# A mixture-of-experts transformer layer on one core: TensorE's attention slots cut into two halves

## The chip, the core and the metric

The kernel runs on one core of a Trainium2 chip. Its engines run side by side and meet through semaphores: TensorE (PE, with its weight loads as PEld), VectorE (DVE), ScalarE (ACT), GpSimd (POOL) and SyncE (SP). TensorE writes its products into eight PSUM banks of 128 partitions by 512 fp32 columns, which VectorE and ScalarE read. The metric is the device time of one execution in microseconds (us).

## The reference, cut to what matters

For eight batches of 512 tokens and 128 channels: layer norm, attention with 16 heads of 8 channels, an output product, a residual sum, a second layer norm, a router that picks two of eight experts for each token, the experts (128 to 512 to 128), and a last residual sum. The part that the change touches is the attention and the small products of the router beside it:

```python
xw = jnp.einsum('bhtd,hde->bhte', x_h, w_att_val)
att = jnp.einsum('bhte,bhse->bhts', xw, x_h) / jnp.sqrt(jnp.asarray(d, x.dtype))
att = jax.nn.softmax(att, axis=-1)
...
o = jnp.einsum('bhts,bhsd->bhtd', att, vx)
...
return o @ out_w.T + out_b
...
logits = jax.nn.relu(x @ rw1 + rb1) @ rw2 + rb2
vals, ids = jax.lax.top_k(logits, K)
```

## The kernel before, in words

The heads are taken four at a time: a group G of four heads, four groups to a batch, 32 groups in all. A group has eight slots (j = 0 to 7). Every engine walks the same list of groups and slots in an order written out by hand; semaphore counts tie the engines together.

The scores of a group are computed twice. The *plain* product (L462, tokens on the partitions) is read by VectorE, which takes the maximum of each row (L927, `neg_max`). GpSimd writes the maxima into the queries' rows and a transposing DMA makes `qm` of them. The *transposed* product with the maxima taken off (`score`, L451) is read by ScalarE, whose exponential writes `probs` (L642). `plain_of` lets the plain products run about a group and a half ahead. Both have a contraction of 64 rows: two heads are stacked on the 128 partitions, head i = 0 on rows 0 to 63 and i = 1 on rows 64 to 127, and a slot holds two transposed and two plain products, bf16, 512 columns each.

Behind these four stands the slot's longer product. In odd slots it is `values` (L476): `probs` times the values, for four heads of 25 columns each, fp32, 512 columns, added up in the bank `acc` over two groups. In even slots it is at most one of the `small` products of the table `SMALL`: transposes of 128 by 128 (avT, oT, zT, yT), the query and value projection (qv, L510), the output product (out, L515), the router's hidden layer in four parts (hid, L520), its logits (logT, logit) and the ranks of the tokens (rank). Of 16 even slots of a batch, one has none.

Three PSUM banks go round among all that ScalarE reads, four among all that VectorE reads, in the order of `turns()`; a product waits until what stood in its bank three or four turns earlier has been read (`need` on `act_read` or `dve_read`). TensorE takes its waits in the order of the program.

After the last group the experts run as a stage of their own (L568 to L591).

Of the kernel before, what the change touches and what calls it, by code (L numbers as in the profile page):

```python
# [46 lines left out]
VSTEP = 25  # L47
UNITS = HG * TT
PAIRS = HG * TT // 2
ACT_BANKS, BANK_ACC, DVE_BANKS = 3, 3, 4  # L50
# [109 lines left out]
def build(nc, x, w_att, wv_w, wv_b, out_w, out_b, rw1, rb1, rw2, rb2, ew1, eb1, ew2, eb2, out):  # L160
# [7 lines left out]
    with ExitStack() as ctx:  # L168
# [12 lines left out]
        w_qv = sb("w_qv", [P, 2, C])  # L181
# [8 lines left out]
        rw1_s = sb("rw1_s", [P, HID])  # L190
# [84 lines left out]
        def dve_bank(name, i, part=0):  # L275
            return ps[:, BANK_ACC + 1 + DVE_TURN[name, i, part] % DVE_BANKS, :]
# [146 lines left out]
        def _(pe):  # L423
# [27 lines left out]
                pe.matmul(act_bank("exp", G, 2 * j + i), ks[G % 4][head, pair, st * P:(st + 1) * P],  # L451
                          qm[G % 2][head, pair, :], start=True, stop=True).then_inc(act_full, 1)

            def plain(X, u, i):

                pair, tt = u // TT, u % TT
                if u == 0 and i == 0:
                    pe.wait_ge(*landed(kT_in, X))
                    pe.wait_ge(*landed(qT_in, X))
                need(pe, dve_read, dve_turn("plain", X, 2 * u + i) - DVE_BANKS)  # L460
                head = slice(STACK * i, STACK * i + STACK)
                pe.matmul(dve_bank("plain", X, 2 * u + i), qs[X % 2][head, pair, tt * P:(tt + 1) * P],  # L462
                          ks[X % 4][head, pair, :], start=True, stop=True).then_inc(dve_full, 1)

            def values(G, st):


                n, b = G % 2, G // GB
                if st == 0:
                    if n == 0:  # L470
                        need(pe, av_out, G // 2)
                    pe.wait_ge(act_read, act_turn("qv", G // GB, 1))
                pe.wait_ge(act_read, act_turn("exp", G, HG * st + HG - 1))
                for h in range(HG):
                    at = VSTEP * (HG * (G % GB) + h) + 16 * (1 - n)
                    mm = pe.matmul(acc[32 * h:32 * h + VSTEP, :], va[b % 3][:, st, at:at + VSTEP], probs[:, st, h, :],  # L476
                                   start=(n == 0 and st == 0), stop=(n == 1 and st == TT - 1))
                mm.then_inc(av_part, 1)

            def token_transposes(bank, tile):  # L480
                for tt in range(TT):
                    mm = pe.transpose(bank[:, tt * P:(tt + 1) * P], tile(tt), ident[:, :])  # L482
                return mm

            def small(name, reader, i, part):
                if reader == "act":
                    need(pe, act_read, act_turn(name, i, part) - ACT_BANKS)
                    bank = act_bank(name, i, part)
                else:
                    need(pe, dve_read, dve_turn(name, i, part) - DVE_BANKS)  # L490
                    bank = dve_bank(name, i, part)
                if name == "avT":
                    pe.wait_ge(av_out, i + 1)
                    mm = token_transposes(bank, lambda tt: av[:, tt * P:(tt + 1) * P])
                elif name == "oT":
                    pe.wait_ge(dve_read, dve_turn("avT", GB // 2 * i + GB // 2 - 1))
                    mm = token_transposes(bank, lambda tt: o_tok[:, tt, :, :].rearrange("p h d -> p (h d)"))
                elif name == "zT":
                    for tt in range(TT):
                        pe.wait_ge(z_done, TT * i + tt + 1)  # L500
                        mm = pe.transpose(bank[:, tt * P:(tt + 1) * P], z[i % 2][:, tt, :], ident[:, :])  # L501
                elif name == "yT":
                    for tt in range(TT):
                        pe.wait_ge(y_norm, TT * i + tt + 1)
                        mm = pe.transpose(bank[:, tt * P:(tt + 1) * P], rec[i % RECS][:, tt, 0, 0:C], ident[:, :])
                elif name == "qv":
                    pe.wait_ge(act_read, act_turn("zT", i))
                    for n in range(2):
                        tt = 2 * part + n
                        mm = pe.matmul(bank[:, n * 2 * C:(n + 1) * 2 * C], zT[:, tt * P:(tt + 1) * P],  # L510
                                       w_qv[:, :, :].rearrange("p a c -> p (a c)"), start=True, stop=True)
                elif name == "out":
                    pe.wait_ge(act_read, act_turn("oT", i))
                    for tt in range(TT):
                        mm = pe.matmul(bank[:, tt * C:(tt + 1) * C], oT[:, tt * P:(tt + 1) * P], w_out[:, :],  # L515
                                       start=True, stop=True)
                elif name == "hid":
                    pe.wait_ge(loaded, 16 * 3)
                    pe.wait_ge(act_read, act_turn("yT", i))
                    mm = pe.matmul(bank, rw1_s[:, part * P:(part + 1) * P], yT[:, :], start=True, stop=True)  # L520
                elif name == "logT":
                    pe.wait_ge(act_read, act_turn("hid", i, HC - 1))
                    for c in range(HC):
                        mm = pe.matmul(bank[32 * c:32 * c + 32, :], rw2_s[:, c, :], hid[:, c, :],  # L524
                                       start=True, stop=True)
                elif name == "logit":
                    pe.wait_ge(act_read, act_turn("logT", i))
                    for tt in range(TT):
                        mm = pe.matmul(bank[:, tt * NE:(tt + 1) * NE], logT[:, tt * P:(tt + 1) * P],  # L529
                                       picker[:, :], start=True, stop=True)  # L530
                elif name == "rank":
                    pe.wait_ge(mask_done, i + 1)
                    for tt in range(TT):
                        pe.matmul(bank[:, 0:TT * NE], before[:, :],
                                  mask[:, tt:tt + 1, :].broadcast_to([P, TT, NE]), start=(tt == 0), stop=False)
                    for tt in range(TT - 1):
                        pe.matmul(bank[:, (tt + 1) * NE:TT * NE], identb[:, :],
                                  mask[:, tt:tt + 1, :].broadcast_to([P, TT - 1 - tt, NE]),
                                  start=False, stop=(tt == TT - 2))
                    for tt in range(TT):  # L540
                        mm = pe.matmul(bank[:, TT * NE:(TT + 1) * NE], onesb[:, :], mask[:, tt, :],
                                       start=(tt == 0), stop=(tt == TT - 1))
                mm.then_inc(act_full if reader == "act" else dve_full, 1)

            for G in range(FIRST, LAST):
                for j in range(SLOTS):
                    X, u = plain_of(G, j)
                    if (G, j) == (-5, 5):
                        raw_weights()
                    if (G, j) == (-3, 6):  # L550
                        raw_biases()
                    for i in range(2):
                        if live(G, NG):
                            score(G, j, i)
                        if live(X, NG):
                            plain(X, u, i)
                    if j == 1 and live(G - 1, NG):
                        values(G - 1, TT - 1)
                    elif j % 2 and j > 1 and live(G, NG):
                        values(G, (j - 3) // 2)  # L560
                    for use in small_uses(G, j):
                        small(*use)

            def rows_T(e, r):
                pe.wait_ge(rl_in[r], 16 * (half(e) + 1))
# [150 lines left out]
        def _(v):  # L716
# [204 lines left out]
            def maximum(X, u):  # L921
                pair, tt = u // TT, u % TT
                if u == 0:
                    need(v, m_done, X - 1)
                for i in range(2):
                    v.wait_ge(dve_full, dve_turn("plain", X, 2 * u + i))
                    v.tensor_reduce(neg_max[X % 2][:, pair, tt, i, :], dve_bank("plain", X, 2 * u + i), AXIS.X,  # L927
                                    ALU.max, negate=True).then_inc(dve_read, 1)

            def side_work(G, j):  # L930
# [400 lines left out]
```

## Time and profile before

| | us |
|---|---|
| median of three runs | 553.81 (552.23 to 554.02) |
| the profiled execution | 554.34 |
| its span | 552.6 |

In the profile a line such as L476 stands for the kernel's line; `64*128 64x512` is a product with 64 rows by 128 columns of weights and 64 rows by 512 columns that stream; xN is how often. In a timeline, neighbouring instructions of one line are merged: the first number is the start of the first, the second the time until the last ends. A matmul's own duration includes its latency, so the step from start to start tells how long TensorE was taken up.

### The profile page before, as it was taken

The numbers are of one execution on the slowest core, as the hardware profiler recorded it, in microseconds if no ns is written. First come the engines' busy times: TensorE is split into PE (matmuls) and PEld (weight loads), VectorE is DVE, ScalarE is ACT, GpSimd is POOL, SyncE is SP. The second block draws the span as 40 slices with busy tenths as digits, with TensorE's granted clock in tenths as the row PEclk, the third lists the DMA queues.
The fourth block names the chain that finished last, engine by engine and source line by source line (L and its number), as shares of the span: only waits on it lengthen the run. The fifth ranks groups of instructions, "written<-read, shape, count | busy, mean of one in ns | idle before, by whom it ended". The sixth has DMA issues, their size and how long they took to land.

```text
span 552.6 us, 9668 instructions
## 1 busy us (share of the span) xinstructions
PE 483.2 (87%) x2975; PEld 171.2 (31%) x2975; DVE 422.3 (76%) x997; ACT 342.4 (62%) x666; POOL 331.6 (60%) x761
## 2 busy tenths in 40 slices
PE   3599999999999999999999999999998624999920
PEld 2132223222322332232233223223222312677720
DVE  6899899988998999899989989998941430344453
ACT  2028877888888888878787887887796111222100
POOL 5965444545385658858885885787375574254540
PEclk9559999999999999999999999999999575999975
DMA  7346656456554454362533444264110002245258
GB/s 207 59 76 120 107 140 115 95 117 116 124 102 99 105 103 96 72 90 43 96 62 58 67 77 83 37 104 59 19 25 3 5 4 59 84 122 145 63 187 301
DMA packets 127915, 50.39 MB, mean 91 GB/s; under 512 B 105850, under 2 KB 120012, under 8 KB 127864
## 3 DMA queue, kind: packets, MB, share of 16 engines
q1 hardware_dynamic: 123064, 44.82, 38.9%
q0 software_dynamic: 3072, 2.52, 1.6%
q10 hardware_dynamic: 1728, 2.43, 1.2%
q8 instruction: 24, 0.39, 0.3%
q14 instruction: 27, 0.22, 0.1%
HBM read 13.64 MB, written 14.78 MB: 51 GB/s over the span
## 4 chain that ended last, share of the span: by engine, by line
PE 75%; DMA 6%; DVE 5%; POOL 4%; issue 4%; ACT 3%; SPq 2%; POOLq 0%; ACTq 0%; DVEq 0%
PE ps L476 20%; PE ps L451 16%; PE ps L462 11%; PE ps L577 6%; PE ps L591 5%; PE ps L520 5%; PE ps L510 3%; ACT probs L642 3%; PE ps L482 2%; POOL dispatched_rows L1251 2%; DVE neg_max L927 2%; PE ps L515 2%; DMA qm<-qa 1%; DMA probs<-expert_rows 1%; PE ps L524 1%
## 5 line engine op out<-in xcount | busy, mean ns | idle before, releaser
L927 DVE TENSOR_REDUCE neg_max<-ps 128x1 f32<-128x512 f32 x512 | 322.6, 681 | 30.3 <-PE ps L462 28.7
L642 ACT ACTIVATE probs<-ps 128x512 f32<-128x512 f32 x512 | 275.1, 600 | 57.9 <-PE ps L451 57.5
L476 PE MATMUL ps<-probs,va 128*25 128x512 f32 x1024 | 135.6, 602 | 0.1
L462 PE MATMUL ps<-ks,qs 64*128 64x512 bf16 x512 | 128.9, 390 | 0.6 <-DVE neg_max L927 0.5
L451 PE MATMUL ps<-qm,ks 64*128 64x512 bf16 x512 | 124.8, 387 | 4.5 <-ACT probs L642 1.7
L451 PEld LDWEIGHTS ps<-qm,ks 64*128 64x128 bf16 x512 | 32.2, 92 | 176.7 <-ACT probs L642 143.9
L1251 POOL DMA_INDIRECT dispatched_rows<-rec,slot x56 | 56.0, 1000 | 17.5 <-issue 15.7
L1132 POOL TENSOR_SCALAR qa<-neg_max 128x16 bf16<-128x16 f32 x32 | 8.4, 263 | 82.0 <-DVE neg_max L927 81.9
L1295 POOL DMA_INDIRECT expert_rows<-q,meta x32 | 31.3, 979 | 37.2 <-DVE q L995 31.4
L462 PEld LDWEIGHTS ps<-ks,qs 64*128 64x128 bf16 x512 | 35.7, 96 | 20.9 <-DVE neg_max L927 13.3
L520 PE MATMUL ps<-yT,rw_s 128*128 128x512 f32 x64 | 37.8, 683 | 0.8 <-ACT yT L676 0.8
L476 PEld LDWEIGHTS ps<-probs,va 128*25 128x25 f32 x1024 | 18.6, 102 | 49.3 <-issue 25.2
L577 PE MATMUL ps<-xT,w 128*128 128x512 f32 x64 | 31.6, 637 | 1.5 <-ACT xT L700 0.8
L591 PEld LDWEIGHTS ps<-w,hT 128*128 128x128 f32 x256 | 29.8, 192 | 5.1 <-issue 5.1
L591 PE MATMUL ps<-w,hT 128*128 128x128 f32 x256 | 29.9, 275 | 0.9 <-DVE hT L981 0.9
L676 ACT ACTIVATE hid<-ps,b_hid 128x512 f32<-128x512 f32 x32 | 22.0, 689 | 8.6 <-PE ps L520 7.0
L700 ACT ACTIVATE xT<-ps 128x512 f32<-128x512 f32 x8 | 4.8, 597 | 36.3 <-PE ps L568 36.3
L991 DVE TENSOR_TENSOR yb<-ps,b 128x256 f32<-128x256 f32 x14 | 5.9, 424 | 26.5 <-PE ps L591 26.5
L704 ACT ACTIVATE hT<-ps,b_hid 128x512 f32<-128x512 f32 x16 | 11.0, 687 | 17.6 <-PE ps L577 16.9
L676 ACT ACTIVATE zT<-ps 128x512 f32<-128x512 f32 x8 | 4.8, 602 | 26.0 <-PE ps L501 26.0
L510 PE MATMUL ps<-w_qv,zT 128*128 128x256 f32 x64 | 20.3, 448 | 0.6 <-ACT w_out L630 0.6
L835 DVE TENSOR_TENSOR logits<-ps,rb_row 128x32 f32<-128x32 f32 x8 | 1.5, 183 | 25.1 <-PE ps L529 25.1
(158 smaller groups left out, 550.1 us busy)
## 6 DMA issues: line engine op xcount, KB each, us to landing
expert_rows<-blank SPq DMA_DIRECT2D x16, 256.0 KB, 2.9
w<-in_L_ffn_ew_dram SPq DMA_DIRECT2D x16, 256.0 KB, 3.1
probs<-expert_rows SPq DMA_DIRECT2D x16, 256.0 KB, 5.3
dispatched_rows<-blank SPq DMA_DIRECT2D x4, 520.0 KB, 3.1
rec_l<-dispatched_rows SPq DMA_DIRECT2D x8, 260.0 KB, 3.8
x_all<-in_L_attn_x_dram SPq DMA_DIRECT2D x8, 256.0 KB, 4.4
out_dram<-probs ACTq DMA_DIRECT2D x8, 256.0 KB, 4.7
dispatched_rows<-rec,slot POOLq DMA_INDIRECT x64, 2.2
```

What stands on the lines that cost most here:

```text
L451: pe.matmul(act_bank("exp", G, 2 * j + i), ks[G % 4][head, pair, st * P:(st + 1) * P], qm[G % 2][head, pair, :], start=True, stop=True).th ...
L462: pe.matmul(dve_bank("plain", X, 2 * u + i), qs[X % 2][head, pair, tt * P:(tt + 1) * P], ks[X % 4][head, pair, :], start=True, stop=True). ...
L476: mm = pe.matmul(acc[32 * h:32 * h + VSTEP, :], va[b % 3][:, st, at:at + VSTEP], probs[:, st, h, :], start=(n == 0 and st == 0), stop=(n = ...
L510: mm = pe.matmul(bank[:, n * 2 * C:(n + 1) * 2 * C], zT[:, tt * P:(tt + 1) * P], w_qv[:, :, :].rearrange("p a c -> p (a c)"), start=True, ...
L520: mm = pe.matmul(bank, rw1_s[:, part * P:(part + 1) * P], yT[:, :], start=True, stop=True)
L577: pe.matmul(ps[:, 2 + c, :], w1[r][:, c * P:(c + 1) * P], xT[r][:, :], start=True, stop=True).then_inc(h_full, 1)
L591: mm = pe.matmul(into, hT[r][:, c, n * P:(n + 1) * P], w2[r][:, c, :], start=(c == 0), stop=(c == HC - 1))
L642: act.activation(probs[:, st, 2 * pair + i, :], act_bank("exp", G, 2 * j + i), ACT.Exp, scale=SCALE).then_inc(act_read, 1)
L676: act.activation(dst, src, func, bias=bias).then_inc(act_read, 1)
L927: v.tensor_reduce(neg_max[X % 2][:, pair, tt, i, :], dve_bank("plain", X, 2 * u + i), AXIS.X, ALU.max, negate=True).then_inc(dve_read, 1)
L1251: pool.indirect_dma_start(out=rec_d, out_offset=bass.IndirectOffsetOnAxis(ap=slot[k % RECS][:, c, tt, :].bitcast(U32), axis=0), in_=rec[k ...
L1295: pool.indirect_dma_start(out=y_d, out_offset=bass.IndirectOffsetOnAxis(ap=meta[r][:, n, 1:2].bitcast(U32), axis=0), in_=y[r][:, n, :], in ...
```

## The change

Each slot is done as two halves, n = 0 and n = 1. A half has one transposed product of head n, one plain product of head 1 - n, and half of the slot's longer product. For `values`, hid and logT a half is 256 of the 512 columns; for the transposes, out and logit two of the four token tiles; for qv one of the two tiles. The rank product stays whole, in the second half. A small product waits for its bank in the first half and signals in the second; the readers and the banks' order stay as they were, but VectorE takes the maxima of the two heads in the other order.

```diff
-            def plain(X, u, i):
+            def plain(X, u, n):
...
-                pair, tt = u // TT, u % TT
-                if u == 0 and i == 0:
+                pair, tt, i = u // TT, u % TT, 1 - n
+                if u == 0 and n == 0:
...
-            def values(G, st):
+            def values(G, st, part):
...
                 n, b = G % 2, G // GB
-                if st == 0:
+                cols = slice(T // 2 * part, T // 2 * (part + 1))
+                if st == 0 and part == 0:
...
-                    mm = pe.matmul(acc[32 * h:32 * h + VSTEP, :], va[b % 3][:, st, at:at + VSTEP], probs[:, st, h, :],
-                                   start=(n == 0 and st == 0), stop=(n == 1 and st == TT - 1))
-                mm.then_inc(av_part, 1)
...
+                    mm = pe.matmul(acc[32 * h:32 * h + VSTEP, cols], va[b % 3][:, st, at:at + VSTEP],
+                                   probs[:, st, h, cols],
+                                   start=(n == 0 and st == 0 and part == 0),
+                                   stop=(n == 1 and st == TT - 1 and part == 1))
+                if part == 1:
+                    mm.then_inc(av_part, 1)
...
-            def small(name, reader, i, part):
+            def small(name, reader, i, part, n):
+
                 if reader == "act":
-                    need(pe, act_read, act_turn(name, i, part) - ACT_BANKS)
+                    if n == 0:
+                        need(pe, act_read, act_turn(name, i, part) - ACT_BANKS)
                     bank = act_bank(name, i, part)
...
+                tiles = range(TT // 2 * n, TT // 2 * (n + 1))
+                cols = slice(T // 2 * n, T // 2 * (n + 1))
...
-                mm.then_inc(act_full if reader == "act" else dve_full, 1)
+                if n == 1:
+                    mm.then_inc(act_full if reader == "act" else dve_full, 1)
...
-                    for i in range(2):
+                    for n in range(2):
                         if live(G, NG):
-                            score(G, j, i)
+                            score(G, j, n)
                         if live(X, NG):
-                            plain(X, u, i)
-                    if j == 1 and live(G - 1, NG):
-                        values(G - 1, TT - 1)
-                    elif j % 2 and j > 1 and live(G, NG):
-                        values(G, (j - 3) // 2)
-                    for use in small_uses(G, j):
-                        small(*use)
+                            plain(X, u, n)
+                        if j == 1 and live(G - 1, NG):
+                            values(G - 1, TT - 1, n)
+                        elif j % 2 and j > 1 and live(G, NG):
+                            values(G, (j - 3) // 2, n)
+                        for name, reader, i, part in small_uses(G, j):
+                            small(name, reader, i, part, n)
```

TensorE's order in the second batch, a slot with `values` and then one with a part of the hidden layer, before:

```order
L451 MATMUL ps<-qm,ks 128x512
L462 MATMUL ps<-ks,qs 128x512
L451 MATMUL ps<-qm,ks 128x512
L462 MATMUL ps<-ks,qs 128x512
L476 MATMUL ps<-probs,va 25x512 x4
L451 MATMUL ps<-qm,ks 128x512
L462 MATMUL ps<-ks,qs 128x512
L451 MATMUL ps<-qm,ks 128x512
L462 MATMUL ps<-ks,qs 128x512
L520 MATMUL ps<-yT,rw_s 128x512
```

And the same two slots after; L477 is now `values` and L528 the hidden layer:

```order
L451 MATMUL ps<-qm,ks 128x512
L462 MATMUL ps<-ks,qs 128x512
L477 MATMUL ps<-probs,va 25x256 x4
L451 MATMUL ps<-qm,ks 128x512
L462 MATMUL ps<-ks,qs 128x512
L477 MATMUL ps<-probs,va 25x256 x4
L451 MATMUL ps<-qm,ks 128x512
L462 MATMUL ps<-ks,qs 128x512
L528 MATMUL ps<-yT,rw_s 128x256
L451 MATMUL ps<-qm,ks 128x512
L462 MATMUL ps<-ks,qs 128x512
L528 MATMUL ps<-yT,rw_s 128x256
```

Where a slot had one group of four products and one longer product, it has two groups of two and two shorter ones.

The second place on TensorE is the slot with the transposes of the attention's output (`o_tok`) near the end of a group, with what stands around it. The waits are in brackets: act_read for a bank that ScalarE has read, dve_read for one that VectorE has. Before:

```order
L476 MATMUL ps<-probs,va 25x512 x3
L451 MATMUL ps<-qm,ks 128x512 [waits act_read]
L462 MATMUL ps<-ks,qs 128x512 [waits dve_read]
L451 MATMUL ps<-qm,ks 128x512 [waits act_read]
L462 MATMUL ps<-ks,qs 128x512 [waits dve_read]
L482 MATMUL ps<-ident,o_tok 128x128 [waits dve_read,act_read]
L482 MATMUL ps<-ident,o_tok 128x128 x3
```

And the same place after, where L486 is now the transposes:

```order
L477 MATMUL ps<-probs,va 25x256 x3
L451 MATMUL ps<-qm,ks 128x512 [waits act_read]
L462 MATMUL ps<-ks,qs 128x512 [waits dve_read]
L486 MATMUL ps<-ident,o_tok 128x128 [waits dve_read,act_read]
L486 MATMUL ps<-ident,o_tok 128x128
L451 MATMUL ps<-qm,ks 128x512 [waits act_read]
L462 MATMUL ps<-ks,qs 128x512 [waits dve_read]
L486 MATMUL ps<-ident,o_tok 128x128 [waits dve_read]
L486 MATMUL ps<-ident,o_tok 128x128
```

The wait for the transposes' bank (act_read) stands ahead of the slot's second score; before, it stood behind it.

## Rows read from the trace of the kernel before

**Rows 1.** The page's first part: busy time, share of the span, instructions.

```profile
PE 483.2 (87%) x2975; PEld 171.2 (31%) x2975; DVE 422.3 (76%) x997; ACT 342.4 (62%) x666; POOL 331.6 (60%) x761
```

**Rows 2.** Busy time by stretch: stretch, length, each engine, TensorE's granted clock, DMA.

```profile
38.83:82.92 44.09, 42.75 (x266) 10.74 (x263) 41.04 (x69) 35.73 (x72) 21.27 (x57) 0.99 0.55 115
82.92:131.23 48.31, 47.84 (x312) 13.24 (x309) 43.20 (x80) 40.25 (x78) 24.86 (x64) 1.00 0.57 110
131.23:180.54 49.31, 49.05 (x331) 14.37 (x328) 44.96 (x99) 40.52 (x81) 26.71 (x73) 1.00 0.52 107
...
328.22:377.20 48.98, 48.05 (x323) 13.83 (x319) 45.32 (x99) 39.44 (x78) 35.35 (x87) 1.00 0.38 67
377.20:424.50 47.30, 46.49 (x300) 13.20 (x296) 29.25 (x71) 38.82 (x76) 25.63 (x62) 1.00 0.20 30
```

**Rows 3.** Timeline of TensorE: start us, us, instruction, count.

```profile
201.56 0.39 PE L451 MATMUL ps<-qm,ks 64*128 64x512 bf16 x2
201.79 0.38 PE L462 MATMUL ps<-ks,qs 64*128 64x512 bf16 x2
202.10 1.13 PE L510 MATMUL ps<-w_qv,zT 128*128 128x256 f32 x4
203.16 0.41 PE L451 MATMUL ps<-qm,ks 64*128 64x512 bf16 x2
...
203.72 1.06 PE L476 MATMUL ps<-probs,va 128*25 128x512 f32 x8
204.71 0.39 PE L451 MATMUL ps<-qm,ks 64*128 64x512 bf16 x2
204.93 0.38 PE L462 MATMUL ps<-ks,qs 64*128 64x512 bf16 x2
205.25 0.66 PE L505 MATMUL ps<-ident,rec 128*128 128x128 f32 x4
205.84 0.39 PE L451 MATMUL ps<-qm,ks 64*128 64x512 bf16 x1
206.07 0.38 PE L462 MATMUL ps<-ks,qs 64*128 64x512 bf16 x1
206.33 0.39 PE L451 MATMUL ps<-qm,ks 64*128 64x512 bf16 x1
206.56 0.38 PE L462 MATMUL ps<-ks,qs 64*128 64x512 bf16 x1
206.86 1.06 PE L476 MATMUL ps<-probs,va 128*25 128x512 f32 x8
207.85 0.39 PE L451 MATMUL ps<-qm,ks 64*128 64x512 bf16 x2
...
208.39 1.13 PE L520 MATMUL ps<-yT,rw_s 128*128 128x512 f32 x2
209.45 0.56 PE L451 MATMUL ps<-qm,ks 64*128 64x512 bf16 x2
```

**Rows 4.** TensorE's timeline in three short windows inside the qv product.

```profile
202.42 0.38 PE L510 MATMUL ps<-w_qv,zT 128*128 128x256 f32 x1
...
202.42 0.59 PE L510 MATMUL ps<-w_qv,zT 128*128 128x256 f32 x2
...
202.63 0.59 PE L510 MATMUL ps<-w_qv,zT 128*128 128x256 f32 x2
```

**Rows 5.** Waits of TensorE's weight loads, 50 to 410 us: in total, times, longest.

```profile
PEld ps L451 <- ACT probs L642: 133.6, 224, 0.8
```

**Rows 6.** Timeline of ScalarE and of VectorE in the stretch of rows 3.

```profile
205.19 1.08 ACT L642 ACTIVATE probs<-ps 128x512 f32<-128x512 f32 x2 [0.21 <-PE ps L451]
206.16 0.60 ACT L676 ACTIVATE yT<-ps 128x512 f32<-128x512 f32 x1
...
206.64 1.28 DVE L927 TENSOR_REDUCE neg_max<-ps 128x1 f32<-128x512 f32 x2
```

More of the change, by code:

```diff
@@ L452, in score @@
                           qm[G % 2][head, pair, :], start=True, stop=True).then_inc(act_full, 1)
-            def plain(X, u, i):
-                pair, tt = u // TT, u % TT
-                if u == 0 and i == 0:
+            def plain(X, u, n):
+                pair, tt, i = u // TT, u % TT, 1 - n
+                if u == 0 and n == 0:
                     pe.wait_ge(*landed(kT_in, X))
                     pe.wait_ge(*landed(qT_in, X))
-                need(pe, dve_read, dve_turn("plain", X, 2 * u + i) - DVE_BANKS)
+                need(pe, dve_read, dve_turn("plain", X, 2 * u + n) - DVE_BANKS)
                 head = slice(STACK * i, STACK * i + STACK)
-                pe.matmul(dve_bank("plain", X, 2 * u + i), qs[X % 2][head, pair, tt * P:(tt + 1) * P],
+                pe.matmul(dve_bank("plain", X, 2 * u + n), qs[X % 2][head, pair, tt * P:(tt + 1) * P],
                           ks[X % 4][head, pair, :], start=True, stop=True).then_inc(dve_full, 1)
-            def values(G, st):
+            def values(G, st, part):
                 n, b = G % 2, G // GB
-                if st == 0:
+                cols = slice(T // 2 * part, T // 2 * (part + 1))
+                if st == 0 and part == 0:
                     if n == 0:
@@ L475, in values @@
                     at = VSTEP * (HG * (G % GB) + h) + 16 * (1 - n)
-                    mm = pe.matmul(acc[32 * h:32 * h + VSTEP, :], va[b % 3][:, st, at:at + VSTEP], probs[:, st, h, :],
-                                   start=(n == 0 and st == 0), stop=(n == 1 and st == TT - 1))
-                mm.then_inc(av_part, 1)
-            def token_transposes(bank, tile):
-                for tt in range(TT):
+                    mm = pe.matmul(acc[32 * h:32 * h + VSTEP, cols], va[b % 3][:, st, at:at + VSTEP],
+                                   probs[:, st, h, cols],
+                                   start=(n == 0 and st == 0 and part == 0),
+                                   stop=(n == 1 and st == TT - 1 and part == 1))
@@ L482, in token_transposes @@
+                if part == 1:
+                    mm.then_inc(av_part, 1)
+            def token_transposes(bank, tile, tiles):
+                for tt in tiles:
                     mm = pe.transpose(bank[:, tt * P:(tt + 1) * P], tile(tt), ident[:, :])
                 return mm
-            def small(name, reader, i, part):
+            def small(name, reader, i, part, n):
                 if reader == "act":
-                    need(pe, act_read, act_turn(name, i, part) - ACT_BANKS)
+                    if n == 0:
+                        need(pe, act_read, act_turn(name, i, part) - ACT_BANKS)
@@ L488, in small @@
                     bank = act_bank(name, i, part)
                 else:
-                    need(pe, dve_read, dve_turn(name, i, part) - DVE_BANKS)
+                    if n == 0:
+                        need(pe, dve_read, dve_turn(name, i, part) - DVE_BANKS)
                     bank = dve_bank(name, i, part)
+                tiles = range(TT // 2 * n, TT // 2 * (n + 1))
+                cols = slice(T // 2 * n, T // 2 * (n + 1))
                 if name == "avT":
                     pe.wait_ge(av_out, i + 1)
-                    mm = token_transposes(bank, lambda tt: av[:, tt * P:(tt + 1) * P])
+                    mm = token_transposes(bank, lambda tt: av[:, tt * P:(tt + 1) * P], tiles)
@@ L495, in small @@
                 elif name == "oT":
                     pe.wait_ge(dve_read, dve_turn("avT", GB // 2 * i + GB // 2 - 1))
-                    mm = token_transposes(bank, lambda tt: o_tok[:, tt, :, :].rearrange("p h d -> p (h d)"))
+                    mm = token_transposes(bank, lambda tt: o_tok[:, tt, :, :].rearrange("p h d -> p (h d)"), tiles)
                 elif name == "zT":
-                    for tt in range(TT):
+                    for tt in tiles:
                         pe.wait_ge(z_done, TT * i + tt + 1)
@@ L502, in small @@
                 elif name == "yT":
-                    for tt in range(TT):
+                    for tt in tiles:
                         pe.wait_ge(y_norm, TT * i + tt + 1)
@@ L507, in small @@
                     pe.wait_ge(act_read, act_turn("zT", i))
[L508 to L511, printed above, removed]
+                    tt = 2 * part + n
+                    mm = pe.matmul(bank[:, n * 2 * C:(n + 1) * 2 * C], zT[:, tt * P:(tt + 1) * P],
+                                   w_qv[:, :, :].rearrange("p a c -> p (a c)"), start=True, stop=True)
                 elif name == "out":
                     pe.wait_ge(act_read, act_turn("oT", i))
-                    for tt in range(TT):
+                    for tt in tiles:
                         mm = pe.matmul(bank[:, tt * C:(tt + 1) * C], oT[:, tt * P:(tt + 1) * P], w_out[:, :],
@@ L519, in small @@
                     pe.wait_ge(act_read, act_turn("yT", i))
-                    mm = pe.matmul(bank, rw1_s[:, part * P:(part + 1) * P], yT[:, :], start=True, stop=True)
+                    mm = pe.matmul(bank[:, cols], rw1_s[:, part * P:(part + 1) * P], yT[:, cols], start=True, stop=True)
                 elif name == "logT":
@@ L523, in small @@
                     for c in range(HC):
-                        mm = pe.matmul(bank[32 * c:32 * c + 32, :], rw2_s[:, c, :], hid[:, c, :],
+                        mm = pe.matmul(bank[32 * c:32 * c + 32, cols], rw2_s[:, c, :], hid[:, c, cols],
                                        start=True, stop=True)
@@ L527, in small @@
                     pe.wait_ge(act_read, act_turn("logT", i))
-                    for tt in range(TT):
+                    for tt in tiles:
                         mm = pe.matmul(bank[:, tt * NE:(tt + 1) * NE], logT[:, tt * P:(tt + 1) * P],
                                        picker[:, :], start=True, stop=True)
-                elif name == "rank":
+                elif name == "rank" and n == 1:
                     pe.wait_ge(mask_done, i + 1)
@@ L924, in maximum @@
                     need(v, m_done, X - 1)
-                for i in range(2):
-                    v.wait_ge(dve_full, dve_turn("plain", X, 2 * u + i))
-                    v.tensor_reduce(neg_max[X % 2][:, pair, tt, i, :], dve_bank("plain", X, 2 * u + i), AXIS.X,
+                for n in range(2):
+                    v.wait_ge(dve_full, dve_turn("plain", X, 2 * u + n))
+                    v.tensor_reduce(neg_max[X % 2][:, pair, tt, 1 - n, :], dve_bank("plain", X, 2 * u + n), AXIS.X,
                                     ALU.max, negate=True).then_inc(dve_read, 1)
```

## The prediction

> **What bounds the kernel now.** I read the page's first part, then the stretches by batch, then TensorE's timeline of some slots, then the activation and vector engines in the same stretch.
>
> TensorE is busy for 87% of the span, VectorE 76%, ScalarE 62% [rows 1]. A mean over stages says little here, so the span is cut where the first score of every fourth group of heads starts, which is one batch. In the full batches (the one from 131.23 stands for four, which end at 328.22, so 49.25 us each) TensorE is busy for 49.05 of that one's 49.31 us, VectorE for 44.96, ScalarE for 40.52 [rows 2], at the full granted clock of 2.4 GHz (1.00). But a matmul record holds its latency too, so busy TensorE isn't TensorE without waits. That is read from start to start [rows 3]. A slot with nothing to wait for: both scores (L451 x2) at 201.56, both plain products (L462 x2) at 201.79, the long product at 202.10, the next slot at 203.16. So 0.23 us, 0.31 us, then 1.06 us of the long product.
>
> Two things in these rows decide the case. First, the scores of the two heads already start together, and so do the plain products, though the program has a plain product between the scores: four products take two streams of 0.23, not four. The Trainium skill says otherwise (TensorE: Matmul & The Clock Gate, Part 3, "The mechanism"): matmuls start and end in program order. By that, the order of now would need three streams a slot; the trace disagrees, with 0.23 + 0.31 from the first score to the long product.
>
> Second, going over from the 64-row products to a 128-row one and back costs time. From the plain products to the long product is 0.31 where a stream is 0.23: 0.08 more. And a long product takes more than its columns: of four products of 256 columns in fp32 the second starts at 202.42, the third at 202.63, and the fourth 0.21 later (0.59 less 0.38) [rows 4]; at 0.215 each, 1024 columns stream in 0.86, but L510 and L520 take 1.06 and L476 0.99; 512 columns (L505) take 0.59 against 0.43. The fixed part is thus 0.20, 0.13 and 0.16. The skill's TensorEngine Tiling (Array Packing), Key Properties, says that a change of tiling mode drains TensorE; the trace agrees, with 0.08 in and 0.13 to 0.20 out. That speaks against this change.
>
> What is left is waiting. After a short slot the second score waits for a bank: at 205.84 and 206.33 the scores start one by one, and that slot takes 2.01 instead of 1.53 [rows 3]. Weight loads of L451 wait for ScalarE's probabilities 224 times [rows 5], most of it under other work.
>
> How much is waiting in a full batch? It has 16 slots with L476 at 0.23 + 0.31 + 0.99 = 1.53, six with L510 or L520 at 1.60, five of transposes at 1.13, three others (out, logT, logit) taken between 1.53 and 1.63, one rank slot taken as a transpose slot, and an empty one at two streams, 0.45: 24.5 + 9.6 + 5.65 + 4.7 + 1.13 + 0.45 = 46.0. Measured 49.25, so 3.2 of waits.
>
> **The change, part by part.**
>
> *The pairing of different heads.* A score of rows 0 to 63 now stands beside a plain product of rows 64 to 127. They can run together as two scores do now, so each half of a slot has one stream and the slot two, as before. Gain in an undisturbed slot: nothing. Where the scores now start one by one, four streams become two; that gain is in the waits below, since it is a wait that parts them.
>
> *The halves.* Each slot gets a second switch in and a second fixed part: 0.08 + 0.13 = 0.21 for L476, 0.08 + 0.20 = 0.28 for L510 and L520, 0.08 + 0.16 = 0.24 for transposes. The trace has no product of 256 columns in two passes; the L505 row, 512 columns at 0.59, is the nearest to one half of L520 (0.43 + 0.20 = 0.63), so the step of the estimate is small. From below: a straight line through 0.59 and 1.06 puts the fixed part at 0.12, so 0.20 a split. Per full batch: 16 x 0.21 + 6 x 0.28 + 5 x 0.24 + 3 x 0.25 = 7.0. The rank slot isn't split. This work is on the path, as TensorE has no other in these slots; it is hidden only where TensorE waits now. A batch without waits is then 53.0, against VectorE's 45 and ScalarE's 41 of work: TensorE alone is the bound.
>
> *Waits that go.* In a slot of 1.74 (1.53 + 0.21), the scores come 0.87 apart, and ScalarE takes 1.08 for two [rows 6]. The bank three turns back is then long read. I let all waits go where no slot is empty.
>
> *A wait that is added.* The first half of a small product read by ScalarE asks for its bank before the slot's second score is issued, so the previous slot's second score must be read by then. Queued behind it on TensorE are that second score, a plain product and the second half; ScalarE and VectorE wait for these. The previous second score started 0.31 + 0.56 before the slot and the small product comes 0.31 into it, 1.18 in all; the score lands 0.39 after its start [rows 3] and ScalarE takes 0.60 for one [rows 6], so it is read at 0.99. Slack 0.19: cost nothing, and if a copy stands in front of it (0.60, the yT row), up to 0.4 in that slot. VectorE's order swaps two heads of equal cost: nothing. No DMA is issued at another place in its queue.
>
> *Where a wait stays.* An empty slot and the L476 slot after it come to 0.45 + 1.74 = 2.19, but VectorE takes 1.29 for two maxima [rows 6], 2.58 for four: 0.4 stays per empty slot. There are one in each full batch, three each in the second and the seventh, four in the eighth: about 14, so 5.4 us.
>
> **The sum, batch by batch.**
> - Batches three to six: 53.0 against 49.25, +3.75 each, +15.0.
> - The second (48.31 [rows 2]; logit and rank missing, so 44.2 without waits, +6.75 of splits = 50.95): +2.6.
> - The seventh (48.98; a transpose and a qv slot missing, 44.2 + 6.5 = 50.7): +1.7.
> - The first (44.09): few small products; 15 x 1.53 + 2 x 1.60 + 2 x 1.13 + 13 x 0.45 = 34.3, +4.2 = 38.5, under VectorE's 41.04. Nothing.
> - The eighth (47.30): its last two groups have no plain products, so today's slot has one stream and the split adds a whole 0.31 and the fixed part. Without waits 19.4 + 20.9 = 40.3; splits 2.7 + 7.1; 50.1: +2.8.
>
> Together +22.1, and the 5.4 that stays: +27.5. Before and after this stretch TensorE has no scores and hardly anything changes. The profiled execution took 554.3 (552.6 of span and 1.8 around it), the median of the runs is 553.8, half a microsecond under it; on the median that gives **581 us**.
>
> **The rivals.**
> - *Waits stay.* The splits are paid and the waits too: batches two to eight hold 13.0 + 4.1 + 4.8 + 7.0 = 28.9 of them. If all stay, 554 + 22.1 + 28.9 = 605; half of them, 591. For it: the added wait. Against it: its slack, and TensorE slower than both readers.
> - *Program order (faster).* If TensorE starts products in program order wherever the records hide it, the new order saves one stream in each of some 240 slots, 55 us, more than the splits cost. VectorE's 45 a batch would then be the bound, some 3.5 less per batch in batches two to seven: about 532. For it the rule named above alone; against it the x2 rows, and 0.54 from first score to long product.
> - *The switches are covered (faster).* The fixed parts may fall into time in which TensorE waited. The splits cost 51 in all (4 x 7.0 + 6.75 + 6.5 + 9.8) and the waits that can go are 23.5, so it decides from a split price under 46% of mine, about 0.11. At nothing it gives 530. Against it: the intervals of 0.31, 0.99 and 1.06 are the same in slots that wait and slots that don't.
> - *The pair doesn't run together.* If a plain product mostly waits for VectorE when its score is ready, each half has two streams: 0.46 for some 220 slots, up to 680. Against it: four banks, and VectorE with 45 of 53.
>
> **How the numbers follow.** Forecast 0.81; waits mostly stay (593 to 605) 0.07; program order 0.03; switches covered 0.03; no measurable change, between these, 0.02; a small slowdown under the range 0.02; no concurrency 0.02. Lower end: the split at 0.20 throughout takes 8 us off and the empty slots' 5 go too: 569. Upper end: half of the waits stay, and two for the rest: 593. About 0.3% is what a measurement of this kernel can tell from no change. Faster 0.06, same 0.02, slower 0.92.
>
> **What would show it.** In the trace of after: a full batch of 53 us, with VectorE still near 45; a score and a plain product starting within 0.02 of each other; 0.31 to each half and 0.56 from a half of L476 to the next score; few slots with longer steps; the first batch at 44. If a full batch is under 50, the price of a split is wrong; if over 55, the waits stayed.

## The result, and the profile after

The changed kernel takes 580.62 us (four runs, 578.90 to 581.78) against 553.85 before: ratio 1.0488, 95% interval 1.0455 to 1.0521. It is slower by 27 us; the forecast was 581. The profiled execution took 580.4 us, with a span of 578.6.

The page's first part after, which answers to [rows 1]:

```profile
PE 512.8 (89%) x4127; PEld 206.5 (36%) x4127; DVE 432.8 (75%) x997; ACT 364.2 (63%) x666; POOL 330.7 (57%) x761
```

TensorE has 1152 more product records (2975 to 4127), as an fp32 product such as values is two of them; the readers have the same number of instructions. Stretches by batch after, cut at the first score of every fourth group as in [rows 2], with the same columns:

```profile
39.67:81.16 41.49, 41.07 (x388) 12.30 (x384) 39.80 (x68) 36.22 (x72) 20.72 (x56) 1.00 0.60 122
81.16:133.00 51.84, 51.82 (x456) 17.50 (x453) 45.57 (x81) 43.26 (x79) 25.22 (x66) 1.00 0.58 103
133.00:186.73 53.73, 53.56 (x475) 19.06 (x472) 47.16 (x99) 43.81 (x81) 26.64 (x73) 1.00 0.46 99
...
348.00:400.03 52.03, 51.86 (x467) 18.09 (x464) 46.83 (x99) 42.32 (x78) 35.50 (x88) 1.00 0.44 64
400.03:451.91 51.88, 51.57 (x454) 18.01 (x450) 28.76 (x71) 41.67 (x77) 25.40 (x60) 1.00 0.15 28
```

The four full batches end at 348.00, so 53.75 each against 49.25. VectorE's busy time in a full batch rises from 44.96 to 47.16 with the same work: one maximum lasts 0.68 before and 0.69 after, but the records of neighbouring ones overlap less.

By batch the span moves by -2.6, +3.5, +18.0 for the four, +3.1 and +4.6; the part ahead of the first score is 0.8 longer (39.67 against 38.83), the part after the scores 1.4 shorter (126.7 against 128.1). Together 26.0, the whole difference of the spans.

TensorE's timeline after (start, us, instruction, count): the second half of a values slot, the first half of a qv slot, then the first scores of a values slot and of the transposes behind it, as in [rows 3]:

```profile
208.38 0.39 PE L451 MATMUL ps<-qm,ks 64*128 64x512 bf16 x1
208.38 0.39 PE L462 MATMUL ps<-ks,qs 64*128 64x512 bf16 x1
208.69 0.63 PE L477 MATMUL ps<-probs,va 128*25 128x256 f32 x8
209.26 0.39 PE L451 MATMUL ps<-qm,ks 64*128 64x512 bf16 x1
209.26 0.39 PE L462 MATMUL ps<-ks,qs 64*128 64x512 bf16 x1
209.66 0.70 PE L518 MATMUL ps<-w_qv,zT 128*128 128x256 f32 x2
...
211.24 0.39 PE L451 MATMUL ps<-qm,ks 64*128 64x512 bf16 x1
...
213.01 0.39 PE L451 MATMUL ps<-qm,ks 64*128 64x512 bf16 x1
```

Score and plain product of a half start together (208.38 and 208.38). Then 0.31 to the half of values and 0.57 to the next score. The values slot from 211.24 to 213.01 takes 1.77, where one without a wait took 1.53.

The table below is worked out from the traces: the time from the first score of a slot to the first score of the next, medians over groups 8 to 25, sorted by the slot's longer product. The kernels P, V and S are described in the next section.

| slot | before | P: pairs alone | V: and values cut | S: and small cut | after |
|---|---|---|---|---|---|
| values, after a long small product | 1.53 to 1.61 | 1.53 | 1.77 | 1.53 | 1.77 |
| values, after transposes | 2.01 | 1.80 | 1.77 | 1.70 | 1.77 |
| values, after the ranks | 2.01 | 1.80 | 1.77 | 1.80 | 1.77 |
| values, after an empty slot | 2.22 | 2.16 | 1.92 | 2.01 | 1.76 |
| transposes | 1.14 | 1.13 | 1.14 | 1.38 | 1.38 |
| hid | 1.60 | 1.59 | 1.59 | 1.90 | 1.90 |
| qv | 1.60 | 1.60 | 1.60 | 1.90 | 1.90 and 1.98 |
| out, logT, logit | 1.63, 1.54, 1.53 | 1.64, 1.53, 1.53 | 1.64, 1.53, 1.53 | 1.97, 1.78, 1.73 | 1.93, 1.78, 1.73 |
| empty | 0.44 | 0.44 | 0.44 | 0.44 | 0.44 |

Before, the waits stood in the values slots behind short slots (2.01 and 2.22). After, the values slots take the same, so these waits are gone, and every slot that is cut is dearer by 0.20 (logit) to 0.31 (hid) than it was without a wait. With the rank slot, which stays whole at 1.14, the slots of a full batch add up to 53.7 of its 53.75, so hardly anything but TensorE's own time is left in it.

### The profile page after: what moved, and what is told of

It reads as the page before. It is cut to its first block, busy times and chain, and to the rows that moved or that the text cites. A ratio compares the mean times of both kernels' runs of the same rounds, so it can differ in the third digit from the quotient of the medians.

```text
span 578.6 us, 12004 instructions
## 1 busy us (share of the span) xinstructions
PE 512.8 (89%) x4127; PEld 206.5 (36%) x4127; DVE 432.8 (75%) x997; ACT 364.2 (63%) x666; POOL 330.7 (57%) x761
## 4 chain that ended last, share of the span: by engine, by line
PE 84%; DMA 4%; issue 3%; POOL 3%; DVE 3%; SPq 1%; ACT 1%; POOLq 0%; ACTq 0%; DVEq 0%
PE ps L451 26%; PE ps L477 25%; PE ps L528 6%; PE ps L586 5%; PE ps L600 5%; PE ps L462 4%; PE ps L518 3%; PE ps L486 3%; PE ps L523 2%; POOL dispatched_rows L1260 2%; PE ps L532 1%; PE ps L537 1%; DMA x_all<-in_L_attn_x_dram 1%; ACT probs L651 1%; DMA expert_rows<-q,meta 1%
## 5 line engine op out<-in xcount | busy, mean ns | idle before, releaser
L936 DVE TENSOR_REDUCE neg_max<-ps 128x1 f32<-128x512 f32 x512 | 333.9, 686 | 41.6 <-PE ps L462 38.1
L651 ACT ACTIVATE probs<-ps 128x512 f32<-128x512 f32 x512 | 295.7, 599 | 67.9 <-PE ps L451 63.3
L462 PE MATMUL ps<-ks,qs 64*128 64x512 bf16 x512 | 193.1, 399 | 0.4 <-DVE neg_max L936 0.4
L451 PE MATMUL ps<-qm,ks 64*128 64x512 bf16 x512 | 188.8, 386 | 1.4 <-ACT probs L651 1.0
L477 PE MATMUL ps<-probs,va 128*25 128x256 f32 x2048 | 161.9, 388 | 0.2
L451 PEld LDWEIGHTS ps<-qm,ks 64*128 64x128 bf16 x512 | 45.7, 93 | 159.8 <-issue 84.1
L477 PEld LDWEIGHTS ps<-probs,va 128*25 128x25 f32 x2048 | 37.4, 102 | 61.3 <-issue 33.2
L462 PEld LDWEIGHTS ps<-ks,qs 64*128 64x128 bf16 x512 | 45.4, 93 | 15.2 <-DVE neg_max L936 12.8
L528 PE MATMUL ps<-yT,rw_s 128*128 128x256 f32 x128 | 44.7, 443 | 0.8 <-ACT yT L685 0.8
L528 PEld LDWEIGHTS ps<-yT,rw_s 128*128 128x128 f32 x128 | 21.0, 199 | 14.8 <-ACT probs L651 6.5
```

The costliest lines, as they stand in the source:

```text
L462: pe.matmul(dve_bank("plain", X, 2 * u + n), qs[X % 2][head, pair, tt * P:(tt + 1) * P], ks[X % 4][head, pair, :], start=True, stop=True). ...
L477: mm = pe.matmul(acc[32 * h:32 * h + VSTEP, cols], va[b % 3][:, st, at:at + VSTEP], probs[:, st, h, cols], start=(n == 0 and st == 0 and p ...
L528: mm = pe.matmul(bank[:, cols], rw1_s[:, part * P:(part + 1) * P], yT[:, cols], start=True, stop=True)
L651: act.activation(probs[:, st, 2 * pair + i, :], act_bank("exp", G, 2 * j + i), ACT.Exp, scale=SCALE).then_inc(act_read, 1)
L936: v.tensor_reduce(neg_max[X % 2][:, pair, tt, 1 - n, :], dve_bank("plain", X, 2 * u + n), AXIS.X, ALU.max, negate=True).then_inc(dve_read, 1)
```

## The experiments

All times are medians of runs beside runs of the kernel before on the same chip, which took 552.9 to 553.6.

**The pairs alone (P).** The loop of the change with the longer product whole and last:

```diff
                     for n in range(2):
                         if live(G, NG):
                             score(G, j, n)
                         if live(X, NG):
                             plain(X, u, n)
-                        if j == 1 and live(G - 1, NG):
-                            values(G - 1, TT - 1, n)
...
+                    if j == 1 and live(G - 1, NG):
+                        values(G - 1, TT - 1)
...
```

> The new pairs (score of one head, plain product of the other), but the longer product whole and behind both pairs. Theory (each extra change between the 64-row pairs and the 128-row product costs 0.08 us in and a fixed part of 0.13 to 0.20 out): no extra change, so nothing of the 27 us is left, and where a score waits for its bank three streams stand in place of four; some 64 such slots at up to 0.23 each: 540 to 554, about 547. Rival A (the cost sits in the small products' earlier bank wait): about 554, as before, since that wait is where it was. Rival B (the halved products themselves are dearer): about 554 too.

Measured 542.44 us, ratio 0.9792 (0.9757 to 0.9827), in the theory's range and under the 554 of both rivals. It is faster than the kernel before. TensorE's timeline, a values slot that waits, and then one that doesn't:

```profile
199.47 0.39 PE L451 MATMUL ps<-qm,ks 64*128 64x512 bf16 x1
199.47 0.39 PE L462 MATMUL ps<-ks,qs 64*128 64x512 bf16 x1
199.95 0.39 PE L451 MATMUL ps<-qm,ks 64*128 64x512 bf16 x1
199.96 0.39 PE L462 MATMUL ps<-ks,qs 64*128 64x512 bf16 x1
200.27 1.06 PE L476 MATMUL ps<-probs,va 128*25 128x512 f32 x8
...
205.51 0.39 PE L451 MATMUL ps<-qm,ks 64*128 64x512 bf16 x1
205.51 0.60 PE L462 MATMUL ps<-ks,qs 64*128 64x512 bf16 x2
205.74 0.38 PE L451 MATMUL ps<-qm,ks 64*128 64x512 bf16 x1
206.05 1.06 PE L476 MATMUL ps<-probs,va 128*25 128x512 f32 x8
207.04 0.39 PE L451 MATMUL ps<-qm,ks 64*128 64x512 bf16 x1
```

Without a wait the second score stands 0.23 behind the first and beside the other plain product, and the slot stays at 1.53 (205.51 to 207.04). Where it waits, it still comes 0.48 behind the first (0.49 in [rows 3]), but its plain product runs beside it, so the long product follows the first score by 0.80 and not by 1.02. Over the stretch a values slot after transposes fell from 2.01 to 1.80. The expectation put three streams in place of four; the trace shows two, with a wait of 0.26 between them. The first three batches, as in [rows 2]:

```profile
38.77:80.47 41.70, 37.84 (x266) 10.05 (x263) 40.23 (x68) 35.63 (x72) 21.00 (x57) 0.98 0.55 121
80.47:127.06 46.59, 45.18 (x312) 12.52 (x309) 43.35 (x81) 40.26 (x79) 24.92 (x65) 1.00 0.53 114
127.06:174.70 47.64, 46.91 (x331) 14.11 (x328) 44.91 (x99) 40.50 (x81) 26.59 (x73) 1.00 0.56 111
```

They stood at 44.09, 48.31 and 49.31. So the pairing gains 11 us, and the halves, from 542.44 to 580.62, cost 38.

**Only values cut (V).** P, with `values(..., n)` inside the loop over n, the small products whole and last.

> Only the values products are halved and spread; the small products are whole, behind the second pair. Theory: 128 splits of 0.21, some 28 us, less the waits that they cover: 555 to 568, about 562, and each half of values 0.56 from its start to the next score. Rival A (earlier bank wait of the small products): no faster or slower than the kernel with the pairs alone. Rival B (halves dearer in themselves): as the theory.

Measured 553.43 us, ratio 1.0000 (0.9982 to 1.0018), just under the range: 11 us over P. Each cut costs 0.24 (1.53 to 1.77), more than the 0.21 expected, but it costs only where there was no wait: behind transposes 1.80 becomes 1.77, behind an empty slot 2.16 becomes 1.92. The timeline of such a slot:

```profile
202.99 0.39 PE L451 MATMUL ps<-qm,ks 64*128 64x512 bf16 x1
203.00 0.39 PE L462 MATMUL ps<-ks,qs 64*128 64x512 bf16 x1
203.31 0.63 PE L477 MATMUL ps<-probs,va 128*25 128x256 f32 x8
203.88 0.39 PE L451 MATMUL ps<-qm,ks 64*128 64x512 bf16 x1
```

**Only the small products cut (S).** P, with `small(name, reader, i, part, n)` inside the loop, and values whole and last.

> Only the small products are halved and spread, with their bank wait ahead of the second score; values is whole. Theory: some 13 splits a batch at 0.24 to 0.28, 22 us in all, less the waits that they cover: 558 to 571, about 564. Rival A (that wait is the cost): all of it, 578 to 582, with TensorE waiting for act_read in front of the first halves. Rival B: as the theory.

Measured 567.67 us, ratio 1.0252 (1.0220 to 1.0283): 25 us over P, in the theory's range and not in rival A's. Transposes go from 1.13 to 1.38 and hid from 1.59 to 1.90. That goes also for out (1.64 to 1.97), logT and logit (1.53 to 1.78 and 1.73). The two parts add up: 11 + 25 = 36 of the 38.

**Cut, but not spread.** The same halves, one behind the other:

```diff
                         if live(X, NG):
                             plain(X, u, n)
+                    for n in range(2):
                         if j == 1 and live(G - 1, NG):
```

> All longer products cut in two as in the change, but the two halves stand one behind the other, after both pairs: the same instructions as the change, without the extra change of mode between them. Theory: as the kernel with the pairs alone, up to 5 us over it for heads that start a little apart twice: 545 to 556. Rival A (earlier bank wait): as before, about 554. Rival B (the halves themselves are dearer, with weights loaded twice): about 581.

Measured 544.42 us, ratio 0.9834 (0.9794 to 0.9874). Every instruction of the change is in it, and it is 36 us faster. Only the place of the halves differs, and with it that of the small products' wait for their bank, so only about 2 of the 38 us are in cutting the products and loading their weights twice.

**The earlier wait alone.** This leaves rival A a chance. P, with that wait ahead of the second pair:

```diff
                     for n in range(2):
+                        if n == 1:
+                            for name, reader, i, part in small_uses(G, j):
+                                if reader == "act":
+                                    need(pe, act_read, act_turn(name, i, part) - ACT_BANKS)
+                                else:
+                                    need(pe, dve_read, dve_turn(name, i, part) - DVE_BANKS)
```

> The kernel with the pairs alone (542.4), but the small product's wait for its bank stands ahead of the slot's second pair, as in the change; no product is cut. Theory (that wait has slack or costs little): 541 to 547. Rival A (the earlier wait holds up the second score and is what the halved small products cost): toward 568.

Measured 546.34 us, ratio 0.9893 (0.9864 to 0.9923). The earlier wait costs 4 us in this kernel (6 by the ratios, as the two ran on different chips), not 25.

**A change of mode.** A product's mode is here whether it takes all 128 rows or half of them. P, with a tiny product between the pairs, of 128 rows in the one kernel and 64 in its twin:

```diff
+                if i == 1:
+                    pe.matmul(act_bank("exp", G, 2 * j + i)[:, 0:NE], ident[0:P, :], ident[0:P, 0:NE],
+                              start=True, stop=True)
```

(The twin has `ident[STACK:P, :]` and `ident[STACK:P, 0:NE]`.)

> The kernel with the pairs alone, and in each slot, between the two pairs, one added tiny product of 128 rows by 128 columns of weights with 8 columns that stream, fp32, into the bank that the second score overwrites: work that the output does not need. Theory (changing between 64 and 128 rows is what costs): 0.09 in and some 0.19 out (as the logit products have it) in 256 slots, 72 us, less some 15 that waits cover: 590 to 605. Rival B (the number and size of the products cost, not the change of mode): as its twin with 64 rows.

> The twin: the same tiny product with 64 rows of weights, on the rows of the second score, so that nothing changes mode between the pairs; also work that the output does not need. Theory: its weight load, 0.11 at most, in 256 slots, part of it under the other rows' stream: 545 to 565, and 30 to 50 us under its twin. Rival B: as its twin.

With 128 rows 625.78 us, ratio 1.1322 (1.1298 to 1.1346); with 64 rows 569.73, ratio 1.0303 (1.0282 to 1.0324). The first is 21 us over its range, the second 5 over, and they lie 56 apart where 30 to 50 was expected. TensorE's timeline with 128 rows:

```profile
202.89 0.39 PE L454 MATMUL ps<-qm,ks 64*128 64x512 bf16 x1
202.90 0.39 PE L465 MATMUL ps<-ks,qs 64*128 64x512 bf16 x1
203.21 0.39 PE L452 MATMUL ps<-ident 128*128 128x8 f32 x2
203.53 0.39 PE L454 MATMUL ps<-qm,ks 64*128 64x512 bf16 x1
```

and with 64 rows:

```profile
201.86 0.39 PE L454 MATMUL ps<-qm,ks 64*128 64x512 bf16 x1
201.86 0.60 PE L465 MATMUL ps<-ks,qs 64*128 64x512 bf16 x2
202.09 0.28 PE L452 MATMUL ps<-ident 64*128 64x8 f32 x2
202.23 0.37 PE L454 MATMUL ps<-qm,ks 64*128 64x512 bf16 x1
```

L452 is the tiny product, in two passes (x2); the expectation had counted its weight load once. From the first score to the second is 0.64 with 128 rows, 0.37 with 64, and 0.23 in P: the tiny product adds 0.41 and 0.14. The 0.27 between them is the price of going over to 128 rows and back, and in time it is 56 us over 256 slots: 0.22 each, as the twin still waits behind short slots, where its values slots take 1.90 and those of the other 1.95 (without a wait 1.66 and 1.95). It lies among what the change pays (0.20 to 0.31 a slot). The twins differ in the rows alone, but that brings two things with it: with 64 rows the other plain product runs beside the tiny one (the second of L465 x2), and the tiny one's weights are loaded ahead (from 201.87, where those of 128 rows load from 203.21, with the product itself). How the price divides among them isn't shown. The Trainium skill (TensorEngine Tiling (Array Packing), Tiling Modes, Key Properties) says that changing the tiling mode drains TensorE, and changing only the tile doesn't; these two kernels agree, with 0.41 and 0.14.

**Whole values between the pairs.** P, with `values` whole after the first pair: the scores are spread out as in the change, with no change of mode more than before.

> The kernel with the pairs alone (542.4), but values stands whole between the two pairs of its slot: as many changes of mode as before, the scores of odd slots spread out as in the change, those of the next slot right behind. Theory (only the number of mode changes is dear): no change of mode more, so 540 to 552; over 542 as far as four scores in a row meet three banks. Rival A' (what costs is the spreading of the scores over the slot): toward 554 or more.

Measured 558.88 us, ratio 1.0099 (1.0070 to 1.0127), outside the theory's range and in that of rival A': by the theory alone the number of mode changes should have decided. TensorE's timeline, from a values slot's second pair on:

```profile
205.40 0.39 PE L451 MATMUL ps<-qm,ks 64*128 64x512 bf16 x1
205.40 0.60 PE L462 MATMUL ps<-ks,qs 64*128 64x512 bf16 x2
205.63 0.59 PE L451 MATMUL ps<-qm,ks 64*128 64x512 bf16 x2
205.84 0.38 PE L462 MATMUL ps<-ks,qs 64*128 64x512 bf16 x1
206.47 1.12 PE L520 MATMUL ps<-yT,rw_s 128*128 128x512 f32 x2 [0.25 <-ACT probs L645]
```

A values slot takes 1.54 (median) now, also behind short slots, but three scores stand 0.2 apart (205.40, 205.63, 205.84), and the hidden layer's product waits for its bank: 0.63 from the last plain product where 0.31 would do. So a hid slot takes 1.90. The waits weren't removed, they moved to the even slots. Where the scores stand among three banks is a second price beside the mode changes. The change itself hardly pays it: its values slots take 1.77 whatever stands ahead of them.

**The other uses of these findings.** The plain product ahead of its score:

> The kernel with the pairs alone, with the plain product ahead of its score in each pair, so that a waiting score no longer holds up the plain product behind it. Theory (the wait that is left ends with the score's bank, and the long product waits for the second score in any case): 539 to 544. Rival (the held-up plain products starve VectorE): 530 to 537.

543.62 us, ratio 0.9824 (0.9794 to 0.9855): as P, in the theory's range. That a held-up plain product starves VectorE finds no support.

A fourth bank for ScalarE, three for VectorE (`ACT_BANKS, BANK_ACC, DVE_BANKS = 4, 4, 3`):

> The kernel with the pairs alone, with four banks for what ScalarE reads and three for VectorE. Theory (the waits left are the second score's for a bank, 0.27 in each values slot after transposes or ranks and 0.6 after an empty slot, some 15 us in all): 528 to 538, unless VectorE's three banks take it back. Rival (VectorE with 45 us a batch is already the bound): 542 or more.

547.71 us, ratio 0.9898 (0.9865 to 0.9931), in the rival's range. One wait between 130 and 330 us (total, times, longest), in P and then here, and a values slot of this kernel behind transposes:

```profile
PEld ps L462 <- DVE neg_max L927: 1.6, 5, 0.4
PEld ps L462 <- DVE neg_max L927: 14.0, 33, 0.8
```

```profile
210.60 0.39 PE L451 MATMUL ps<-qm,ks 64*128 64x512 bf16 x1
210.68 0.39 PE L462 MATMUL ps<-ks,qs 64*128 64x512 bf16 x1
210.91 0.38 PE L451 MATMUL ps<-qm,ks 64*128 64x512 bf16 x1
211.28 0.39 PE L462 MATMUL ps<-ks,qs 64*128 64x512 bf16 x1
211.60 1.06 PE L476 MATMUL ps<-probs,va 128*25 128x512 f32 x8
```

Now the second plain product is late (0.37 behind its score) and the values slot takes 1.90 (median) behind transposes: there the wait for ScalarE's banks has become one for VectorE's. That VectorE is the bound, the rival's reason, isn't shown: it is the number of its banks that shows.

Values cut only behind an even slot without a small product:

> The kernel with the pairs alone, with values cut and spread only where the even slot ahead has no small product, some 30 slots. Theory (a cut costs 0.24, and there it stands in a wait of 0.3 to 0.7): the 14 such slots in the steady part gain 0.3 each, 537 to 541. Rival B' (a cut costs wherever it stands): 545 to 550.

540.88 us, ratio 0.9769 (0.9740 to 0.9798). In range and the lowest median, but its interval overlaps P's; between the two the runs don't decide.

**The order in the program.** The kernel before, with both scores ahead of both plain products:

```diff
                     for i in range(2):
                         if live(G, NG):
                             score(G, j, i)
+                    for i in range(2):
                         if live(X, NG):
                             plain(X, u, i)
```

> The kernel before, with both scores ahead of both plain products in the program, else as it was. Theory (TensorE already starts the second score beside the first one, ahead of the plain product that stands between them): nothing changes in an undisturbed slot, 550 to 557. Rival (products start in program order, so the order before needs three streams a slot): one stream of 0.23 saved in some 240 slots, down to VectorE's bound, about 532.

Measured 553.09 us, ratio 1.0002 (0.9988 to 1.0015): no change. The x2 rows of [rows 3] show what happens on the chip: a product of the free row half starts ahead of an older one that waits for the busy half. By the Trainium skill's rule (TensorE: Matmul & The Clock Gate, Part 3, "The mechanism": start and end in program order) this order would have saved a stream in each slot; it saves nothing.

## Why the prediction was right, and where its steps were not

The bound, the direction and the cause held: TensorE sets the end in the full batches, a slot cut in two pays for a second change of mode, and the waits that go give part of it back.

- *Pairing, nothing in an undisturbed slot:* right (1.53 in P). That four streams become two where a score waits was counted among the waits that go; P shows it by itself, as 11 us, with the wait for the bank still between the two.
- *Price of a split, 0.21, 0.28 and 0.24:* mis-sized by a little. Measured 0.24 for values, 0.30 to 0.31 for qv and hid, 0.24 to 0.25 for transposes, and for out, logT and logit 0.29, 0.25 and 0.20 where 0.25 was taken. A half of values takes 0.31 to 0.32 in and 0.57 out where 0.31 and 0.56 were forecast, about a hundredth in each of four places. A full batch is 53.75 where 53.0 was forecast, and 0.4 for its empty slot; the sixteen values slots make 0.5 of the difference.
- *Waits that go:* right; values slots are at 1.77 whatever stands ahead of them.
- *The added wait, at nothing:* 4 to 6 us in the kernel with that wait alone. In the change itself its trace is one of the two qv slots of a batch, 1.98 where the other has 1.90: its first half starts 0.40 behind the score (209.26 and 209.66), not 0.32.
- *0.4 stays per empty slot:* wrong in the full batches. Empty and values slot take 0.44 + 1.76 there, which is TensorE's own time. The step took the 1.29 of two merged maxima for VectorE's pace, but that stretch holds the end of the second one too: ten in a row take 6.06 in the rows below, which is 0.60 each. Four at this pace still need 2.39, more than 2.20; that a lone empty slot costs nothing all the same we put down to VectorE's four banks, in which work may wait, and this isn't shown by itself. Where every even slot is empty, late in the first batch, the pace shows: empty and values slot take 2.39 together, from 76.37 on, and the values slot's first plain product, at 77.00, is 0.18 behind its score at 76.82. The seventh and the eighth batch have two values slots each that wait like this, for 0.27 and 0.37, so some 1.3 of the 5.4 us stayed. VectorE's and TensorE's timelines after:

```profile
73.87 6.06 DVE L936 TENSOR_REDUCE neg_max<-ps 128x1 f32<-128x512 f32 x10
76.37 0.39 PE L451 MATMUL ps<-qm,ks 64*128 64x512 bf16 x1
76.38 0.60 PE L462 MATMUL ps<-ks,qs 64*128 64x512 bf16 x2
76.60 0.59 PE L451 MATMUL ps<-qm,ks 64*128 64x512 bf16 x2
77.00 0.39 PE L462 MATMUL ps<-ks,qs 64*128 64x512 bf16 x1
```

- *The first batch, nothing:* wrong; it gained 2.6. P has it at 41.70 already, so nearly all of that is the pairing. The step held VectorE's 41.04 of work against 38.5 and took today's 44.09 for what stays, but it held waits for ScalarE's banks: its values slots behind empty ones mostly took 2.22 before and take 1.76 to 1.95 after.

With the 0.4 put where it was expected, the forecast by batch was 0 for the first, +3.8 for the second, +16.6 for the four full ones, +2.9 and +4.4; measured were -2.6, +3.5, +18.0, +3.1 and +4.6, and -0.6 outside of them. The splits that were sized too low and the two terms that were too high partly made up for each other, so the sum met 581 closer than its terms did.

## What to carry to other kernels

Count how often TensorE goes from one row tiling to another: here each round trip more costs 0.20 to 0.31 us, with half of a longer product in between or with 8 columns (0.27), so fewer and longer stretches of a kind cost less. Take such a change apart before dropping it: the pairing alone is 2.1% faster than before (1.7 to 2.4), hidden here under the halves' cost of 38 us. And moving a wait is not removing it: a fourth bank for one reader, or scores spread out without cutting, moved it to the next product in line.

## What was not expected of the hardware

A tiny fp32 product of 128 rows between two pairs holds TensorE up for 0.41 us although only 8 columns stream; with 64 rows it is 0.14. And TensorE fills a free half of its rows ahead of the program's order, so that putting both scores first made no difference (ratio 1.0002).
